# Hidden rows of a quantised feed-forward layer kept as pairs of neighbouring elements

### What does this kernel compute?

```python
def fp4_quant_dequant(x):          # BLOCK = 16, along the last dimension
    xb = x.reshape(shape[:-1] + (shape[-1] // BLOCK, BLOCK))
    scale = jnp.maximum(jnp.max(jnp.abs(xb), axis=-1, keepdims=True) / 6.0, 1e-12)
    idx = jnp.searchsorted(_MID, jnp.abs(xb / scale))
    return (_GRID[idx] * jnp.sign(xb / scale) * scale).reshape(shape)

def fp4_linear(x, w):
    return jnp.einsum('bsk,nk->bsn', fp4_quant_dequant(x), fp4_quant_dequant(w))

# cross-attention: 16 heads of 32, queries from layernorm(x), keys and values from 120 context rows
x = x + jnp.tanh(g_xattn[0]) * attention(layernorm(x), ctx, fside, mask)
# feed-forward: w_gate, w_up are (1408, 512), w_down is (512, 1408)
xn = layernorm(x)
h = jax.nn.silu(fp4_linear(xn, w_gate)) * fp4_linear(xn, w_up)
x = x + jnp.tanh(g_ffn[0]) * fp4_linear(h, w_down)
```

### Which lines change?

The order of elements in a hidden row changes from (16 elements, 88 blocks) to (8 pairs, 88 blocks, 2 neighbours). The row of 88 reciprocal scales, and the two f16 parts of the scales, are each written twice over, as rows of 176, so that they can be repeated 8 times instead of 16. The multiplication by 1 - 2^-21 moves into the operation that writes the doubled reciprocals, which adds one operation to the quantising of a hidden row (11 steps instead of 10). The quantised activation rows of 512 keep their order. The down weights are brought into the new order as they are scaled; the parts of their scales move to the space of `qs`. Gate and up rows are loaded by twice as many DMAs, each filling every second partition. The lists of tasks of all five engines get a new order within a step. The block maximum is taken over the two axes (pair, neighbour) instead of one.

```diff
--- before.py
+++ after.py
@@ -176,7 +176,7 @@
         hhl = sb("hhl", [P, 2, I], F16)
         hh, hl = hhl[:, 0, :], hhl[:, 1, :]
         hsc = sb("hsc", [P, 6, HB])
-        hsp = sb("hsp", [P, 2, HB], F16)
+        hsp = sb("hsp", [P, 2, 2 * HB], F16)
         hrow = sb("hrow", [P, 4])
         hT = ha[:, :].bitcast(F16).rearrange("p (m r) -> p m r", r=P)
 
...
@@ -282,7 +283,7 @@
         v_hi, v_lo = sem("v_hi"), sem("v_lo")
         held = sem("held")
 
-        XQ_N, HQ_N = 7, 10
+        XQ_N, HQ_N = 7, 11
         PARTS = 5
 
         ht_bank = [y[:, :].bitcast(F16).rearrange("p (m r) -> p m r", r=P) for y in (ps_t, ps_t, ps_f[1])]
@@ -291,12 +292,13 @@
         g_banks = [y[:, :].bitcast(F16).rearrange("p (m r) -> p m r", r=P) for y in (ps_f[1], ps_f[0])]
         d_banks = [y[:, :].bitcast(F16).rearrange("p (m r) -> p m r", r=P) for y in (ps_d, ps_f[1], ps_f[0])]
 
-        def quantise(ve, step, n, T, absolute, parted, src, amax_view, v, a, hilo, sc, sp, nb, row):
+        def quantise(ve, step, n, T, absolute, parted, src, amax_view, v, a, hilo, sc, sp, nb, run, row):
 
 
 
 
             amax, scale, inv = (sc[:, i, :] for i in range(3))
+            twice = sc[:, 4:6, :].rearrange("p i b -> p (i b)")
             k = [0]
 
             def after():
@@ -307,14 +309,16 @@
                 ins.then_inc(step, 1)
 
             def over(s):
-                return s.unsqueeze(1).to_broadcast([P, BLOCK, nb])
-
-            v3, a3 = (y.rearrange("p (j b) -> p j b", j=BLOCK) for y in (v, a))
-            both = hilo.rearrange("p s (j b) -> p s j b", j=BLOCK)
+                return s.unsqueeze(1).to_broadcast([P, rows_, run * nb])
+
+            rows_ = BLOCK // run
+            v3, a3 = (y.rearrange("p (j b) -> p j b", j=rows_) for y in (v, a))
+            both = hilo.rearrange("p s (j b) -> p s j b", j=rows_)
             grid3 = both[:, 1, :, :]
 
             def scales():
-                done(nc.vector.tensor_reduce(amax, amax_view, AX.X, ALU.max, apply_absolute_value=True))
+                done(nc.vector.tensor_reduce(amax, amax_view, AX.X if run == 1 else AX.XY, ALU.max,
+                                             apply_absolute_value=True))
                 after()
                 done(nc.vector.tensor_scalar(scale, amax, 1.0 / 6.0, 1e-12, ALU.mult, ALU.max))
 
@@ -322,7 +326,13 @@
                 after()
                 done(nc.vector.reciprocal(inv, scale))
                 after()
-                done(nc.vector.scalar_tensor_tensor(v3, src, TIE, over(inv), ALU.mult, ALU.mult))
+                if run == 1:
+                    done(nc.vector.scalar_tensor_tensor(v3, src, TIE, over(inv), ALU.mult, ALU.mult))
+                else:
+                    done(nc.vector.tensor_scalar(twice.rearrange("p (b e) -> p b e", e=run),
+                                                 inv.unsqueeze(2).to_broadcast([P, nb, run]), TIE, None, ALU.mult))
+                    after()
+                    done(nc.vector.tensor_tensor(v3, v3, over(twice), ALU.mult))
 
             def parts():
                 done(nc.vector.tensor_reduce(row[:, 0:1], scale, AX.X, ALU.max))
@@ -343,18 +353,20 @@
             def products():
                 after()
                 ve.wait_ge(parted, T.at(PARTS, PARTS))
-                done(nc.vector.tensor_tensor(both, grid3.unsqueeze(1).to_broadcast([P, 2, BLOCK, nb]),
-                                             sp[:, :, :].unsqueeze(2).to_broadcast([P, 2, BLOCK, nb]), ALU.mult))
+                done(nc.vector.tensor_tensor(both, grid3.unsqueeze(1).to_broadcast([P, 2, rows_, run * nb]),
+                                             sp[:, :, :].unsqueeze(2).to_broadcast([P, 2, rows_, run * nb]),
+                                             ALU.mult))
                 assert k[0] == n, (k[0], n)
 
             return scales, values, parts, rounding, to_grid, products
 
 
-        V_DONE = 4
+        XV_DONE, HV_DONE = 4, 5
 
         def xq_args(src):
             return (src.rearrange("p (b j) -> p j b", j=BLOCK), src.rearrange("p (b j) -> p b j", j=BLOCK),
-                    xv[:, :], xa[:, :], xhl[:, :, :], xsc, xsp, XB, None)
+                    xv[:, :], xa[:, :], xhl[:, :, :],
+                    xsc, xsp, XB, 1, None)
 
         block = stack.enter_context(nc.Block())
 
@@ -395,9 +407,10 @@
                 n = CH[c] * BLOCK // P
                 y = wgu32(4 * c, 2 * n).rearrange("p (t k) -> p t k", k=D)
                 for g, w in enumerate((w_gate, w_up)):
-                    rows = w[2 * c * P:(2 * c + n) * P, :].rearrange("(b t e) k -> t e b k", b=CH[c], t=n)
+                    rows = w[2 * c * P:(2 * c + n) * P, :].rearrange("(b t e j) k -> t j e b k", b=CH[c], t=n, j=2)
                     for t in range(n):
-                        sp.dma_start(y[:, g * n + t, :], rows[t]).then_inc(gu_in[c], 16)
+                        for j in range(2):
+                            sp.dma_start(y[j::2, g * n + t, :], rows[t, j]).then_inc(gu_in[c], 16)
 
             def load_x(T):
                 if (T + -4).begun():
...
@@ -513,11 +528,11 @@
                                              src[32 * a:32 * a + 32, :, :]).then_inc(ks_in, 16)
 
                 if T.begun():
-                    loads(); side(); store(); keys(); queries(); hidden_t(); probs_t(0); probs_t(1)
+                    loads(); keys(); store(); side(); queries(); hidden_t(); probs_t(0); probs_t(1)
                     quantised_t()
                 else:
-                    side(); keys(); queries(); loads(); probs_t(0); probs_t(1); hidden_t(); store()
-                    quantised_t()
+                    side(); hidden_t(); keys(); queries(); probs_t(0); loads(); probs_t(1); quantised_t()
+                    store()
 
             run(sp, step)
             for i in range(4):
@@ -539,9 +554,10 @@
                 pool.partition_all_reduce(wsc[:, a:b], wmp[:, a:b], P, RMAX).then_inc(w_all, 1)
 
             def down(r):
-                pool.tensor_tensor(h[:, r, :].rearrange("p (j b) -> p j b", j=BLOCK),
-                                   wd32[:, r, :].rearrange("p (b j) -> p j b", j=BLOCK),
-                                   d_inv[:, r * HB:(r + 1) * HB].unsqueeze(1).to_broadcast([P, BLOCK, HB]), ALU.mult)\
+                pool.tensor_tensor(h[:, r, :].rearrange("p (j b e) -> p j b e", j=BLOCK // 2, e=2),
+                                   wd32[:, r, :].rearrange("p (b j e) -> p j b e", j=BLOCK // 2, e=2),
+                                   d_inv[:, r * HB:(r + 1) * HB].unsqueeze(1).unsqueeze(3)
+                                   .to_broadcast([P, BLOCK // 2, HB, 2]), ALU.mult)\
                     .then_inc(wv_ok, 1)
 
             def low(i):
@@ -562,7 +578,17 @@
             po.wait_ge(w_lo, 4)
             pool.memset(ph[:, :, :, :, SK:P], 0.0).then_inc(pad_ok, 1)
 
-            def scale_parts(T, ready, parted, sc, sp, fac):
+            def scale_parts(T, ready, parted, sc, sp, fac, run):
+
+                def wide(y):
+                    if run == 1:
+                        return y
+                    return y.unsqueeze(2).to_broadcast([P, y.shape[1], run])
+
+                def part(i):
+                    if run == 1:
+                        return sp[:, i, :]
+                    return sp[:, i, :].rearrange("p (b e) -> p b e", e=run)
 
                 scale, sf, c9, d9 = (sc[:, i, :] for i in (1, 3, 4, 5))
                 po.wait_ge(*ready)
@@ -572,9 +598,9 @@
                 po.wait_ge(parted, T.at(PARTS, 2))
                 pool.tensor_tensor(d9, c9, sf, ALU.subtract).then_inc(parted, 1)
                 po.wait_ge(parted, T.at(PARTS, 3))
-                pool.tensor_tensor(sp[:, 0, :], c9, d9, ALU.subtract).then_inc(parted, 1)
+                pool.tensor_tensor(part(0), wide(c9), wide(d9), ALU.subtract).then_inc(parted, 1)
                 po.wait_ge(parted, T.at(PARTS, 4))
-                pool.tensor_tensor(sp[:, 1, :], sf, sp[:, 0, :], ALU.subtract).then_inc(parted, 1)
+                pool.tensor_tensor(part(1), wide(sf), part(0), ALU.subtract).then_inc(parted, 1)
 
             def rstd(T, rs, ln, mv, dst):
                 po.wait_ge(ln, T.at(4, 3))
...
@@ -650,10 +676,10 @@
                                            khi[:, :, :], ALU.subtract).then_inc(k_low, 1)
 
                 if T.begun():
-                    softmax(0); softmax(1); softmax(2); mask_term(); queries_low(); hidden_parts(); norm1()
-                    norm2(); softmax(3); row_parts(); keys_values_low()
+                    softmax(0); softmax(1); queries_low(); hidden_parts(); norm1(); norm2(); mask_term()
+                    softmax(2); softmax(3); row_parts(); keys_values_low()
                 else:
-                    softmax(0); softmax(1); queries_low(); mask_term(); norm1(); norm2(); softmax(2)
+                    mask_term(); queries_low(); softmax(0); softmax(1); norm1(); norm2(); softmax(2)
                     softmax(3); hidden_parts(); row_parts(); keys_values_low()
 
```

(113 more changed lines are left out.)

### What did one profiled run look like?

One profiled execution on the slowest core, in us unless ns is written; L12 is line 12 of the kernel. 1 busy time (PEld: TensorE's weight loads), 2 busy tenths in 40 slices (PEclk: granted clock), 3 DMA queues, 4 the chain that ended last, 5 costly groups with the idle time before them and its releaser, 6 DMA issues.

```text
span 2249.2 us, 47873 instructions
## 1 busy us (share of the span) xinstructions
PE 1999.8 (89%) x16200; PEld 1136.9 (51%) x16200; DVE 2077.5 (92%) x4858; ACT 1279.4 (57%) x3430; POOL 1389.9 (62%) x1505
## 2 busy tenths in 40 slices
PE   0245899999999999999999999999999999999995
PEld 0234555555555555555555555555555555555442
DVE  6988899999999999999999999999999999999984
ACT  2456656665566555665566656565656656566520
POOL 2333576676766667666766667666676666766621
PEclk9956999999999999999999999999999999999997
DMA  7012445555555545555555545556454555545531
GB/s 254 14 33 50 88 101 96 110 111 101 99 102 106 118 89 103 104 111 102 101 101 105 120 94 102 100 111 115 95 110 90 117 110 101 101 98 105 99 64 35
DMA packets 700933, 222.98 MB, mean 99 GB/s; under 512 B 676752, under 2 KB 676752, under 8 KB 700688
## 3 DMA queue, kind: packets, MB, share of 16 engines
q1 hardware_dynamic: 700688, 219.93, 49.0%
HBM read 41.95 MB, written 16.78 MB: 26 GB/s over the span
## 4 chain that ended last, share of the span: by engine, by line
PE 46%; DVE 21%; SPq 12%; issue 6%; DMA 5%; POOL 2%; ACT 1%; DVEq 0%; POOLq 0%; ACTq 0%
PE ps_d L1262 7%; PE ps_d L1264 7%; PE ps_d L1263 7%; SPq L498 6%; PE ps_f L1262 6%; PE ps_f L1263 6%; PE ps_f L1264 6%; DMA ha<-hhl 5%; SPq L512 5%; DVE hsc L317 4%; PE ps_s L1357 2%; DVE h L325 1%; DVE h L1068 1%; DVE hhl L346 1%; DVE xn L1107 1%
## 5 line engine op out<-in xcount | busy, mean ns | idle before, releaser
L1262 PE MATMUL ps_f<-WGU,xqT 128*128 128x512 f16 (+1 forms) x1536 | 557.2, 363 | 36.1 <-DVE h L1068 35.8
L1263 PE MATMUL ps_f<-WGU,xqT 128*128 128x512 f16 (+1 forms) x1536 | 556.0, 362 | 0.0
L1264 PE MATMUL ps_f<-WGU,xqT 128*128 128x512 f16 (+1 forms) x1536 | 555.9, 362 | 0.0
L737 ACT ACTIVATE sg<-ps_f,un 128x256 f32<-128x256 f32 (+1 forms) x384 | 174.5, 454 | 594.8 <-PE ps_f L1264 594.0
L595 POOL TENSOR_TENSOR se<-se,gp 128x480 f32<-128x480 f32 x256 | 353.7, 1382 | 212.5 <-ACT se L769 212.5
L769 ACT ACTIVATE se<-se,nmax 128x120 f32<-128x120 f32 x1024 | 389.9, 382 | 64.1 <-DVE nmax L1089 63.1
L599 POOL TENSOR_TENSOR se<-se,rden 128x480 f32<-128x480 f32 x256 | 253.6, 991 | 234.6 <-DVE rden L1119 224.3
L1262 PE MATMUL ps_d<-WD,ha 128*128 128x512 f16 x704 | 268.2, 381 | 33.7 <-DMA ha<-hhl 33.6
L1263 PE MATMUL ps_d<-WD,ha 128*128 128x512 f16 x704 | 267.4, 380 | 0.0
L1264 PE MATMUL ps_d<-WD,ha 128*128 128x512 f16 x704 | 267.3, 380 | 0.0
L1262 PEld LDWEIGHTS ps_f<-WGU,xqT 128*128 128x128 f16 x1536 | 150.2, 98 | 195.3 <-DVE h L1068 52.3
(11 more groups left out here) (177 smaller groups left out, 4588.0 us busy)
## 6 DMA issues: line engine op xcount, KB each, us to landing
xin<-in_x SPq DMA_DIRECT2D x64, 256.0 KB, 3.0
qs<-qhi SPq DMA_DIRECT2D x512, 32.0 KB, 1.9
out_rows<-x SPq DMA_DIRECT2D x64, 256.0 KB, 2.7
qs<-qlo SPq DMA_DIRECT2D x256, 32.0 KB, 1.9
cx<-in_ctx SPq DMA_DIRECT2D x16, 240.0 KB, 3.5
mraw<-in_mask_BxSxS_ik SPq DMA_DIRECT2D x64, 60.0 KB, 2.6
gp<-in_fside_BxSxS SPq DMA_DIRECT2D x64, 60.0 KB, 2.8
ks<-khi SPq DMA_DIRECT2D x128, 30.0 KB, 1.9
```

Source lines behind the costliest of these rows:

```text
L737: act.activation(sg[:, c % 2, 0:w], ps_f[c % 2][:, 0:w], ACT.Silu, scale=un[:, 4:5])\
L1262: mm(out_, a[0], b[0], start=first, stop=False)
L1263: mm(out_, a[0], b[1], start=False, stop=False)
L1264: return mm(out_, a[1], b[0], start=False, stop=last)
```

### How long did it take before?

| what | value |
|---|---|
| device time, median of 3 | 2249.22 us (2246.22 to 2251.38) |
| profiled execution, its own time / its span | 2251.02 us / 2249.2 us |
| granted TensorE clock, mean | 0.973 |
| TensorE (PE) busy | 1999.8 us, 89% |
| VectorE (DVE) busy | 2077.5 us, 92% |
| ScalarE (ACT) busy | 1279.4 us, 57% |
| GpSimd (POOL) busy | 1389.9 us, 62% |
| 1200 to 1600 us: PE busy / DVE busy of 400 us | 388.66 us / 384.31 us |
| 1200 to 1600 us: ACT busy / POOL busy of 400 us | 242.47 us / 272.45 us |

### What was predicted before the run?

VectorE and TensorE were taken to bound the kernel together; of 77 us less VectorE work over 64 tiles, 38 us were to reach the end, nothing net at the start: 2249 - 38 = 2211 us, between 2180 and 2255.

### Faster or slower?

The kernel now needs 1.1% more time.

The changed kernel takes 2273.43 us (2270.69 to 2276.3) against 2250.3 us before: a ratio of 1.0106, 95% interval 1.0086 to 1.0126. It is slower by about 23 us, where 38 us less were forecast.

The account below looks back on a forecast made before the run.

Parts of the forecast that it names:

- nothing net at the start: Before the tiles: no net change in time expected, though 22 more weight loads are issued and the blocks' values come from pairs too.
- The maximum: VectorE's block maximum over the gate-times-up rows: neighbouring pairs halve the jumps, 3621 ns to 2.1 us, removing 1.5 us a tile.
- The doubled inverse: VectorE's added operation writing 176 reciprocal elements: about 0.3 us a tile with its wait, estimated above the 88-element scaling's 217 ns.
- the sum: VectorE's net change a tile: -1.2 us, with the 1408-element product, f16 products and gate-times-up writes staying as they are.
- The step from VectorE's work to the tile: From -1.2 us of VectorE, 0.6 us a tile reaches the end, 38 us; TensorE's waits, 0.94 us a tile, are the ceiling.
- New waits from the new order of tasks: In the tiles, only in the slower case: the new order of tasks adds 0.2 us of waits a tile.
- its way to a slower kernel: Paired reads save nothing; doubled inverse and waits add 32 us, giving 2281 us; slower by over 0.2% had chance 0.17.

### Why was the prediction wrong?

**The main cause of the slower kernel is the loading of the gate and up weights.** The changed kernel loads them with 44 DMAs, and in 40 of them the outermost source dimension has 4 rows; before, it had 8 in 20 of 22. They moved at 101 GB/s instead of 203, and the first feed-forward matmul started at 238.8 us instead of 222.6. With the old loads put back and all else changed (the hidden elements then get the wrong weight rows, at the same amount of work), the kernel took 2253.4 us instead of 2273.4: 20 of the 23 us. With 16 as the outermost size, and still every second partition as the destination, the loads ran at about 300 GB/s and the kernel took 2249.8 us. The prediction took "nothing net at the start". That step failed by 20 us: it counted 22 more issues and never asked how many engines carry one DMA. The Trainium skill, DMA: Bandwidth & Descriptors, "Why a DMA increments its semaphore by 16 and not by 1", says that the number of engines is the largest one up to 16 that divides the slowest dimensions of both sides. For outermost sizes of 8, 4 and 16 that gives as many engines, and the traces agree: half, a quarter and nearly all of the engine time busy.

The 20 us are a third of the miss, since the forecast of 2211 us was 62 us short. With the old loads the kernel was still no faster than before (ratio 1.0014, interval 1.0001 to 1.0027). The other 42 us are a gain in the tiles that didn't come and a cost of the new lists; both are told below.

**The maximum: right direction, too small a size.** The prediction took it that pairs halve the jumps and bring the maximum from 3.62 to 2.1 us; it took 1.62 us, the time of a sequential read. The Trainium skill, SBUF — State Buffer, "Door 1: The DMA port swizzle", says that SBUF has lines of 16 bytes and that two accesses to a line are enough for full rate. By that rule a pair of f32 is no slower than a row, and the trace agrees (1620 ns for pairs, 1618 ns for the row).

**The doubled inverse was sized well** at about 0.3 us a tile: 254 ns in the changed kernel. With the new order of elements alone, lists and loads as before, VectorE's busy time fell by 1.3 us a tile, (1532.2 - 1465.5) / 51, where 1.2 us were forecast. That match is partly luck. The maximum gave 0.5 us more than forecast, and some of that was lost again in operations that the sum held at their old time, above all the scaling of the 88 block maxima, which took 217 ns on average before, 444 ns with the new order of elements alone and 595 ns in the changed kernel.

**The step from VectorE's work to the tile failed too.** The prediction took half of the freed time, 0.6 us a tile or 38 us, out of TensorE's waits. The new order of elements alone gave 8 us, and a tile of its trace took 31.23 us against 31.20 before: TensorE was busy for 1554.7 of the 1600 us from 400 to 2000 us both times, and its waits came to 43.8 us against 44.3. With only the maximum made faster, by reading 16 elements in sequence in the kernel before, 2.0 us a tile came off that instruction and the kernel took 2238.4 us instead of 2249.7: 11 us of 128. The maximum stands ahead of VectorE's part of the attention result, and that result comes from TensorE and ScalarE at its own time: with the faster maximum ScalarE waited 86.3 us for TensorE's product there, against 86.0 before. VectorE got there sooner and waited 58.4 us between 400 and 2000 us, where it had not waited before (57.1 us with the new order of elements alone); TensorE's wait for the gate-times-up products, further down the list, stayed at 23.0 us (23.6 before). A total of busy time doesn't say this; the place of the instruction in its list does.

**New waits from the new order of tasks came in addition.** The prediction had them in its way to a slower kernel, at 0.2 us a tile. With the old loads in both, the kernel took 2253.4 us with the new lists and 2243.6 with the old ones: 10 us, or 0.15 us a tile. The rest of that way, paired reads that save nothing, didn't happen, and the loads were not in it, so its 2281 us lies near the measured time by luck. TensorE's waits from 400 to 2000 us in the changed kernel, and the windows from 800 to 1600 us (length, then busy us of PE, PEld, DVE, ACT, POOL, then granted clock, DMA share, GB/s) of before and of after:

```profile
PE ps_s L1389 <- DMA qs<-qhi: 28.1, 14, 3.5
PE ps_f L1294 <- DVE h L1101: 7.5, 14, 0.7
PE ps_d L1294 <- DMA ha<-hhl: 4.0, 5, 1.1
```

```profile
800.00:1200.00 400.00, 387.80 (x3193) 219.75 (x3192) 382.50 (x947) 242.51 (x679) 269.11 (x294) 1.00 0.54 105
1200.00:1600.00 400.00, 388.66 (x3117) 218.11 (x3116) 384.31 (x947) 242.47 (x665) 272.45 (x297) 1.00 0.54 104
```

```profile
800.00:1200.00 400.00, 390.38 (x3176) 219.30 (x3175) 363.91 (x943) 240.36 (x681) 272.24 (x295) 0.99 0.54 104
1200.00:1600.00 400.00, 390.68 (x3187) 220.81 (x3186) 364.55 (x960) 236.97 (x677) 273.15 (x295) 0.99 0.55 105
```

With 2.9 us of smaller ones TensorE's waits add up to 42.5 us, about as much as before (44.3), but 28.1 of them are now in 14 long ones for the query rows. And the granted clock is 0.98 to 0.99, where it was 1.00. Behind one such wait:

```profile
1040.00:1045.00 5.00, 3.02 (x15) 1.30 (x13) 4.43 (x8) 0.76 (x2) 3.18 (x5) 0.98 0.30 49
1045.00:1050.00 5.00, 4.94 (x24) 2.62 (x25) 4.85 (x19) 0.24 (x1) 4.71 (x5) 0.68 1.09 174
```

TensorE was busy for 3.02 of the 5 us from 1040, and in the next 5 us the granted clock was 0.68, part of it at the lower level of 1.2 GHz. The trace holds nine such stretches between 400 and 2100 us, 41 us together, some 20 us of TensorE work lost; before there was none. That the clock is what the lists cost isn't shown alone. Ten executions with the new lists and the old loads point that way: the slowest took 2263.2 us at a mean granted clock of 0.962, the fastest 2250.8 us at 0.970. But with the first two groups of scores moved behind two chunks of the feed-forward products, the clock was full again nearly throughout and a tile still took (2276.3 - 273.8) / 63 = 31.79 us: VectorE then waited 74.8 us for the scores, and the kernel took 2299.9 us.

The sum from before: -8 us for the new order of elements alone, +10 for the lists, +20 for the loads, 22 of the 23 us measured.

**What stays open.** TensorE isn't the only thing that holds the new order of elements back. With a third of the down projection's matmuls left out (2.4 us a tile), the kernel before fell by 47 us, and the one with the new order of elements (lists and loads as before) by only 15. In the second, VectorE waited 59.8 us for a GpSimd power of one element a partition. But when that power was moved ahead in GpSimd's list, the kernel got slower by 59 us, and with all matmuls by 77 us: GpSimd then stood waiting, from 400 to 2000 us, for the VectorE result that the power needs (169.3 us with all matmuls, 0.2 without the move), and the parts of the hidden scales behind it came late. Which chain it is wasn't settled.

### What carries over to other kernels?

When a layout change reorders a load, compare the outermost size of the DMA's access pattern with the old one, and look at the DMA busy share of that stretch. A steady share of a half or a quarter, as here, is the sign that a transfer uses only part of the engines. Before time taken from a busy engine is counted as gained, find the next instruction in that engine's list that waits for another engine, and ask who sets its time: here most of what was saved ahead of such a wait came back as the wait. In lists tuned against each other, moving one small task can cost more than it could save, here 77 us, since what it waits for then holds up everything behind it in its list.

### What did the runs show of the hardware?

Some operations of GpSimd and VectorE took very different times at the same shape. GpSimd's power of one element a partition took 0.55 to 2.05 us. The VectorE layer norm of 512 elements took 1244 ns on average before and 543 ns in the changed kernel, where it has another place in the lists, and the product with the inverse of the 512-element rows went the other way, from 1038 to 1608 ns. In one tile before, a layer norm of 1.43 us began at 1212.61 us, while a GpSimd product ran from 1211.84 to 1213.75 us. The Trainium skill, SBUF — State Buffer, "SBUF: two separate sides", says that these two engines share a pair of ports as an exclusive lock, which a GpSimd instruction, or a VectorE one in a two-port mode or with two SBUF inputs, holds for its whole length. The durations would fit that; no run here isolated it.

A maximum over 1408 f32 elements that lie 352 bytes apart took VectorE 3621 ns, against 1618 ns in sequence, and neighbouring pairs (1620 ns) were enough to lose all of the penalty.
